# A block of two feed-forward parts around attention on one core: the mask of every second diagonal bank goes to VectorE, the last low part too, up products move between value products, the last chunk is stored by tile

**Profiler page.** How to read it: one execution, slowest core, us unless ns; L and a number is a source line. 1 busy time by engine, 2 the same in 40 slices (tenths; PEclk the granted TensorE clock), 3 DMA queues, 4 the chain that set the end, 5 groups by cost and what they waited for, 6 DMA issues and landing times. The chain is left out here.

```text
span 1265.3 us, 21731 instructions
## 1 busy us (share of the span) xinstructions
PE 1235.9 (98%) x8132; PEld 866.6 (68%) x8132; DVE 799.4 (63%) x1529; ACT 603.3 (48%) x938; POOL 381.9 (30%) x557
## 2 busy tenths in 40 slices
PE   9999999999999998999999999999988999999998
PEld 7988888888888865444444444444434998888997
DVE  6655565655555489888888888888842444444441
ACT  6455352625254230666666666766665223332222
POOL 3243342524241420223222222222222233322223
PEclk9999999999999998999999999999999999999999
DMA  8021110202020475656666455564021121111100
GB/s 300 1 83 38 47 63 22 75 9 84 5 80 17 103 156 75 107 101 95 98 100 110 85 87 87 88 103 75 22 60 43 51 53 34 42 41 38 49 17 17
DMA packets 85888, 87.41 MB, mean 69 GB/s; under 512 B 16396, under 2 KB 68620, under 8 KB 85516
## 3 DMA queue, kind: packets, MB, share of 16 engines
q1 hardware_dynamic: 85592, 86.01, 31.7%
q10 hardware_dynamic: 192, 0.02, 0.0%
HBM read 51.75 MB, written 33.84 MB: 68 GB/s over the span
## 5 line engine op out<-in xcount | busy, mean ns | idle before, releaser
L1425 DVE TENSOR_REDUCE part_mx<-bank 128x1 f32<-128x512 f32 (+2 forms) x576 | 364.2, 685 | 60.7 <-PE bank L1712 58.4
L1180 ACT ACTIVATE PT<-big 128x1024 f32<-128x1024 f32 (+3 forms) x384 | 298.2, 810 | 184.5 <-PE big L1731 183.9
L584 ACT ACTIVATE silu<-big 128x512 f32<-128x512 f32 x128 | 76.8, 600 | 276.9 <-PE big L526 259.1
L1712 PE MATMUL bank<-K,Q 96*128 96x128 bf16 (+2 forms) x1280 | 200.2, 265 | 2.4 <-DVE part_mx L1425 2.4
L1000 POOL TENSOR_SCALAR_AFFINE_SELECT PT<-PT 128x256 f32<-128x256 f32 x256 | 104.0, 409 | 312.2 <-ACT PT L1180 308.9
L1731 PE MATMUL big<-Q,K 99*128 99x512 bf16 (+3 forms) x768 | 189.0, 330 | 5.5 <-ACT PT L1180 3.8
L1712 PEld LDWEIGHTS bank<-K,Q 96*128 96x128 bf16 x1280 | 101.8, 98 | 113.4 <-DVE part_mx L1425 56.5
L1746 PE MATMUL bank<-PT,Vg 128*32 128x512 f32 (+3 forms) x1536 | 164.5, 500 | 1.8 <-ACT PT L1180 1.3
L548 PE MATMUL bank<-wd_h,gT_h 128*128 128x256 f32 x512 | 147.6, 288 | 5.4 <-POOL gT_l L671 5.4
L548 PE MATMUL bank<-wd_h,gT_l 128*128 128x256 f32 x512 | 144.5, 282 | 0.0
L548 PE MATMUL bank<-wd_l,gT_h 128*128 128x256 f32 x512 | 144.3, 282 | 0.0
(11 more groups left out here) (219 smaller groups left out, 2000.4 us busy)
## 6 DMA issues: line engine op xcount, KB each, us to landing
Q<-q_parts SPq DMA_DIRECT2D x192, 64.0 KB, 4.9
K<-k_parts SPq DMA_DIRECT2D x96, 128.0 KB, 5.2
v_groups<-va SPq DMA_DIRECT2D x32, 256.0 KB, 2.5
Vg<-v_groups SPq DMA_DIRECT2D x16, 512.0 KB, 7.9
o_groups<-Osb SPq DMA_DIRECT2D x32, 256.0 KB, 2.5
o_in<-o_groups SPq DMA_DIRECT2D x128, 32.0 KB, 1.8
o_in<-o_sums SPq DMA_DIRECT2D x128, 32.0 KB, 1.8
out<-X SPq DMA_DIRECT2D x8, 512.0 KB, 2.9
```

The lines of the kernel that those rows point to most:

```text
L584: act.activation(silu[:, j % 2, :], half(j % 2), ACT.Silu).then_inc(f.silu_done.sem, 1)
L1180: act.activation(PT[:, h0:h0 + 2, 0:w], st[:, :, 0:w], ACT.Exp, scale=SCALE).then_inc(p_done.sem, 1)
L1425: dve.tensor_reduce(part_mx[:, g % 2, col:col + (nh - 1) * CT + 1:CT, slot], s, AX.X, ALU.max).then_inc(ring_free.sem, 1)
L1712: last = pe.matmul(s[:, j * nk * P:(j + 1) * nk * P], Q[g][0:PARTS, qt // CT, h0 + j, qt % CT * P:(qt % CT + 1) * P], K[g][0:PARTS, h0 + j ...
```

**Old kernel.**

- median of 3 runs: 1265.41 us (1264.92 to 1268.54)
- the profiled execution: 1267.05 us, span 1265.3 us
- TensorE (PE) busy: 1235.9 us, 98%
- VectorE (DVE) busy: 799.4 us, 63%
- ScalarE (ACT) busy: 603.3 us, 48%
- GpSimd (POOL) busy: 381.9 us, 30%
- row maxima on VectorE, L1425: x576, 364.2 us, mean 685 ns
- last store from X, 512 KB each: x8, 2.9 us from issue to landing
- stores of 256 KB from Osb: x32, 2.5 us from issue to landing

**Task.**

```python
# x: (4, 1024, 256) f32; 16 heads of 16; 4 memories; feed-forward width 1024
x = x + 0.5 * ffn(layernorm(x))          # ffn: (silu(x Wg) * (x Wu)) Wd
x = x + attention(layernorm(x))
x = x + 0.5 * ffn(layernorm(x))

def attention(x):
    q, k, v = x @ w_q.T, x @ w_k.T, x @ w_v.T
    mem_out = retrieve(q, memories, memory_norms)        # linear attention, 4 memories
    scores = einsum('bhqd,bhkd->bhqk', q, k) * 16 ** -0.5
    local_out = softmax(where(causal, scores, -1e9)) @ v
    g = sigmoid(gate)
    return (g * mem_out + (1 - g) * local_out) @ w_o.T
```

**Patch.** The mask of the diagonal unit of every odd query tile is left out on TensorE (except for the first group and the first half of the second): VectorE adds the mask from SBUF and takes the maximum in one `tensor_tensor_reduce` per head, four of 128 columns for a bank, each with a result of one column, where one `tensor_reduce` of 512 columns stood. The sum is written back into the bank. These are 58 of 128 diagonal banks; the fixed order of the steps is computed with the same constants as before. In the first feed-forward part the low part of the last of eight pieces of a chunk moves from GpSimd to VectorE, and two copies of key parts on ScalarE move behind the last high part. In the last turn the transposes of the second part's first chunk move from step 8 to step 10, and its first pair of up products comes before the last value product, in two ring banks. The last chunk is stored in four pieces of 128 KB instead of one of 512 KB.

```diff
+def masked_by_dve(G, u):
+    in_front = G == 0 or G == 1 and u < NU0
+    return UNITS[u][5] == 3 and UNITS[u][0] % 2 == 1 and not in_front
...
-BEGIN = (2, 4, 8)
+BEGIN = (2, 4, 7, 10)
...
-            walk2.insert(walk2.index(("scores2", quad, 0)) if quad < NQ else -1, ("begin", phase))
+            walk2.insert(walk2.index(("scores2", quad, 0)), ("begin", phase))
+        walk2.insert(-1, ("begin", len(BEGIN)))
...
+        def up_bank(f, c, j):
+            if f.second and first(c) and j == 0:
+                return bank[3][:, :], bank[0][:, :]
+            return half(j % 2), half(2 + j % 2)
...
         def pe_ffn_up(pe, f, c, more):
-            for j in range(FK):
+            for j in range(1 if first(c) else 0, FK):
                 pe_up(pe, f, c, j)
...
# stores (SyncE)
-                    sp.wait_ge(ffn2.x_done.sem, ffn2.x_done.after(ffn2.down_at(c) + (CT - 1)))
-                    sp.dma_start(out_v[:, c * CT:(c + 1) * CT, :],
-                                 X[:, c * CT:(c + 1) * CT, :]).then_inc(ffn2.stored, 16)
+                    n = 1 if c == LAST else CT
+                    for t in range(0, CT, n):
+                        tiles = slice(c * CT + t, c * CT + t + n)
+                        sp.wait_ge(ffn2.x_done.sem, ffn2.x_done.after(ffn2.down_at(c) + t + n - 1))
+                        sp.dma_start(out_v[:, tiles, :], X[:, tiles, :]).then_inc(ffn2.stored, 16)
...
# first feed-forward part: GpSimd
-                    pool_lo(pool, ffn1, c, j)
+                    if j < FK - 1:
+                        pool_lo(pool, ffn1, c, j)
+                    else:
+                        pool.wait_ge(ffn1.lo_done.sem, ffn1.lo_done.after(c * FK + FK - 2))
+                        pool.wait_ge(last_lo, c + 1)
+                        pool.sem_inc(ffn1.lo_done.sem, 1)
...
# ScalarE
-                        elif j == 7:
-                            middle(k, 2)
-                            middle(k, 3)
...
                 if k >= 0:
                     norms_T(k)
+                    middle(k, 2)
+                    middle(k, 3)
...
# VectorE, after the eight pieces of a chunk
+                dve.wait_ge(ffn1.hi_done.sem, ffn1.hi_done.after(c * FK + FK - 1))
+                dve.tensor_tensor(gT[1][:, FK - 1, :], ffn1.gated[:, (FK - 1) % 2, :], gT[0][:, FK - 1, :].bitcast(F32),
+                                  ALU.subtract).then_inc(last_lo, 1)
                 if c < LAST:
                     dve_xT(dve, ln_f, c + 1, main_bank[0:2])
...
# VectorE, row_max
-                dve.tensor_reduce(part_mx[:, g % 2, col:col + (nh - 1) * CT + 1:CT, slot], s, AX.X,
-                                  ALU.max).then_inc(ring_free.sem, 1)
+                if masked_by_dve(G, u):
+                    for j in range(GH):
+                        last = dve.tensor_tensor_reduce(s[:, j, :], s[:, j, :], mask_f[:, :], 1.0, -3.0e38,
+                                                        ALU.add, ALU.max,
+                                                        part_mx[:, g % 2, col + j * CT:col + j * CT + 1, slot])
+                    last.then_inc(ring_free.sem, 1)
+                else:
+                    dve.tensor_reduce(part_mx[:, g % 2, col:col + (nh - 1) * CT + 1:CT, slot], s, AX.X,
+                                      ALU.max).then_inc(ring_free.sem, 1)
...
# TensorE, scores1 and the last turn
-                diag = kt == qt
+                diag = kt == qt and not masked_by_dve(b * GROUPS + g, u)
...
-                            elif a[0] == 2:
+                            elif a[0] == 3:
                                 pe_xT(pe, ln_f, CHUNKS, bank)
+                            elif a[0] == 4:
                                 pe.wait_ge(ln_f.xl_done, (CHUNKS + 1) * DK)
+                                pe_up(pe, ffn2, 0, 0)
```

More of the change, by code:

```diff
@@ L347, in build @@
             mask = sb("mask", [P, GH, P], BF16, r)
+            mask_f = sb("mask_f", [P, P], F32, r)
             part_mx = sb("part_mx", [P, 2, 2 * MX, SLOTS], F32, r)
@@ L364, in build @@
         up_in = {n: [sem(f"{n}{i}_in") for i in range(UP)] for n in ("wg", "wu")}
+        last_lo = sem("last_lo")
         consts, ident_ok, mask_ok = sem("consts"), sem("ident_ok"), sem("mask_ok")
+        mask_f_ok = sem("mask_f_ok")
         up_hi, up_lo = sem("up_hi"), sem("up_lo")
@@ L528, in products @@
             return last
+        def up_bank(f, c, j):
+            if f.second and first(c) and j == 0:
+                return bank[3][:, :], bank[0][:, :]
+            return half(j % 2), half(2 + j % 2)
         def pe_up(pe, f, c, j):
             i = c * FK + j
-            for w, dst, ready, free in ((wgs, half(j % 2), f.g_ready, f.silu_done),
-                                        (wus, half(2 + j % 2), f.u_ready, f.mul_done)):
+            g_bank, u_bank = up_bank(f, c, j)
+            for w, dst, ready, free in ((wgs, g_bank, f.g_ready, f.silu_done),
+                                        (wus, u_bank, f.u_ready, f.mul_done)):
                 pe.wait_ge(free.sem, free.after(i - 2))
@@ L583, in act_silu @@
             act.wait_ge(free.sem, free.after(i - 2))
-            act.activation(silu[:, j % 2, :], half(j % 2), ACT.Silu).then_inc(f.silu_done.sem, 1)
+            act.activation(silu[:, j % 2, :], up_bank(f, c, j)[0], ACT.Silu).then_inc(f.silu_done.sem, 1)
         def act_hi(act, f, c, j):
@@ L636, in dve_mul @@
             dve.wait_ge(f.lo_done.sem, f.lo_done.after(i - 2))
-            dve.tensor_tensor(f.gated[:, j % 2, :], silu[:, j % 2, :], half(2 + j % 2),
+            dve.tensor_tensor(f.gated[:, j % 2, :], silu[:, j % 2, :], up_bank(f, c, j)[1],
                               ALU.mult).then_inc(f.mul_done.sem, 1)
@@ L912, in ffn2_pair @@
                         store_sums(B - 1)
-                    sp.wait_ge(ffn2.x_done.sem, ffn2.x_done.after(ffn2.down_at(c) + (CT - 1)))
-                    sp.dma_start(out_v[:, c * CT:(c + 1) * CT, :],
-                                 X[:, c * CT:(c + 1) * CT, :]).then_inc(ffn2.stored, 16)
+                    n = 1 if c == LAST else CT
[3 more added lines that the diff above has]
+                        sp.dma_start(out_v[:, tiles, :], X[:, tiles, :]).then_inc(ffn2.stored, 16)
             for b in range(B):
                 ffn2_pair(b, b == B - 1)
-            sp.wait_ge(ffn2.stored, 16 * CHUNKS)
+            sp.wait_ge(ffn2.stored, 16 * (CHUNKS - 1 + CT))
         @block.gpsimd
@@ L972, in _ @@
             pool.memset(mask[:, :, :], 0.0).then_inc(mask_ok, 1)
+            pool.memset(mask_f[:, :], 0.0).then_inc(mask_f_ok, 1)
             pool.wait_ge(mask_ok, 1)
@@ L975, in _ @@
                                pattern=[[0, GH], [-1, P]], channel_multiplier=1).then_inc(mask_ok, 1)
+            pool.wait_ge(mask_f_ok, 1)
+            pool.affine_select(out=mask_f[:, :], in_=mask_f[:, :], compare_op=ALU.is_ge, fill=MASKED, base=0,
+                               pattern=[[-1, P]], channel_multiplier=1).then_inc(mask_f_ok, 1)
             pool.wait_ge(mask_ok, 2)
@@ L1190, in core_turn @@
                             act_proj(act, ffn2, 0)
-                        elif step == "begin" and a[0] == 2:
+                        elif step == "begin" and a[0] == 3:
                             act_xT(act, ln_f, CHUNKS, bank)
@@ L1466, in core_turn @@
                                 dve_norm(dve, ln_f, CHUNKS, 0)
-                            else:
+                            elif a[0] == 3:
                                 dve_xT(dve, ln_f, CHUNKS, bank)
@@ L1500, in _ @@
             start(START[(4 + BT) * EARLY:])
+            dve.wait_ge(mask_f_ok, 2)
             for b in range(B):
```

**Effect.**

| | before | after |
|---|---|---|
| median | 1265.76 us (1264.92 to 1268.54, 4 runs) | 1246.71 us (1245.83 to 1249.22, 4 runs) |
| the profiled execution | span 1265.3 us | 1246.30 us, span 1244.6 us |

What follows compares the result with a forecast made beforehand. The prediction took TensorE to bound the kernel between about 500 and 920 us, with VectorE the next limit. From 1265.4 us it took 5 (core), 3 (first feed-forward part), 3 (last turn) and 0.5 (last store): 1254 us, range 1244 to 1265.

Steps and rivals of the forecast that it cites:

- TensorE bounds the core, and VectorE is the next limit: Between about 500 and 920 us, TensorE is busy for all 30.00 us of a 30 us stretch, VectorE for 25.57.
- VectorE would take 1.2 to 1.5 us for a masked bank: In the core, four masked pieces replace a whole-bank read of 0.64 us; about 5 of 12.8 us are kept.
- the two engines would come out level: In 30 us of the core, TensorE would need 29.1 us and VectorE 28 to 29.2 us.
- TensorE would wait for a ring bank: In the core, with three banks in the ring, TensorE waits for VectorE, so about 5 of 12.8 us are kept.
- The first feed-forward part gives 3 us: TensorE waits 5.4 us in 8 waits for GpSimd's last low part; VectorE takes about half GpSimd's time: -3 us.
- The last turn gives 3 us: Waits for the normalized input and its low part, 1.5 and 1.6 us, are covered by value products: -3 us.
- The smaller last store gives 0.5 us: At the kernel's end, the smaller last store gives some -0.5 us.
- The strongest way to the other side: In the core, masked banks of 1.9 us make VectorE the limit; about 14 us lost, 1273 us; chance of slower 0.11.

**Why the prediction was right in direction and range, and which of its terms were off.**

The prediction said 1254 us, 11.5 us less than before, in a range of 1244 to 1265; the kernel took 1246.7 us, 19 us less. The main cause of the outcome is that TensorE, the bounding engine, lost 58 mask products of 0.22 us, 12.8 us in all, and that 8.2 us of those were kept in the core: with the mask alone put back on TensorE the core took 7.9 us more and the kernel 1255.5 us. Next come waits of TensorE that went, 7.0 us in the first feed-forward part and 4.7 in the last turn, and a last store that lands 1.2 us sooner. All four terms of the forecast were too small, so that their misses added up, and the result lies 2.7 us inside the lower end of the range.

- *TensorE bounds the core, and VectorE is the next limit.* Right. TensorE stayed busy for 29.96 of 30 us, and VectorE rose from 25.57 to 27.73.
- *VectorE would take 1.2 to 1.5 us for a masked bank, the two engines would come out level, and 5 of 12.8 us would be kept.* Mis-sized: 0.95 us a bank, because the read of a piece's result (142 ns) runs beside the next piece and pieces follow each other every 0.20 to 0.25 us. VectorE kept some 2 us in 30 free, and 8.2 us were kept. That TensorE would wait for a ring bank (one of the three banks in which it leaves scores for VectorE's row maxima) is right for most of what was lost: in each group of four heads two places grew, by 0.20 and 0.07 us, and with VectorE taking the plain maximum, no mask on either engine, the 0.20 us went, a group took 27.77 us instead of 27.98, the core 3.4 us less and the kernel 1243.4 us. The cause of the 0.07 us stays open.
- *The first feed-forward part gives 3 us of the 5.4 us that TensorE waits there, as VectorE takes about half of GpSimd's time for the low part of a chunk's last piece.* The wrong step. VectorE took 1.02 us against 1.29, not half, and yet the gain was 7.0 us. First, the wait was misread: seven of the eight waits, 5.0 us, are in this part, and even they are too small a measure. TensorE's records overlap, and from start to start the products of the last piece came 0.94 us after the one in front where 0.12 is the rule, with another 0.1 us for the start after the pause; product by product the seven places give 6.7 of the 7.0 us. Second, the prediction gave no weight to ScalarE's two copies, which the change moved behind the last high part (the rounded one, from which the low part is made): that part came 0.7 us earlier relative to the one before. Neither half does it alone: with the copies put back ahead of the high part the first part was 4.7 us longer (half of it at another wait, for a copy of memory norms that comes behind the high part), with the low part back on GpSimd 4.7, with both back 6.7.
- *The last turn gives 3 us from two waits, for the normalized input and its low part, that value products cover.* Right in mechanism, short by a third wait: the up products that moved ahead of the last value product also cover 1.3 us of waiting for the last exponential. With the last turn put back the kernel took 1252.3 us, and from the first output projection on it was 4.4 us longer, with all three waits back.
- *The smaller last store gives 0.5 us.* Mis-sized: from the start of the last product to the end it is 4.1 us before the change and 2.9 us after it, and 2.9 us in all six experiments, which kept the small store; no run put the store alone back. That the whole second part is only 0.5 us shorter in the changed kernel's trace hides this, as its products took some 0.6 us more there.
- *The strongest way to the other side, a masked bank of 1.9 us that makes VectorE the limit.* It didn't come: half of that was measured, 0.95 us.

**What to carry to other kernels.**

Where one engine bounds a stage and another is at 85%, work moved to the second pays until the banks between them run out of slack: price the moved work by the distance from one start to the next, not by the sum of the instructions' lengths. A wait that a profile shows is a lower bound where the engine's records overlap; measure it from start to start. If a wait ends with a chain over two engines, look at what stands ahead of the chain in both queues: shortening one alone may leave most of it.

**What the runs showed of the hardware.**

A subtraction of two SBUF tensors on VectorE is held up while GpSimd runs one of its own. The last low part of 128x512 took 0.69 us where GpSimd was idle (with ScalarE's two copies put back ahead of the high part), and 1.02 us in the changed kernel, where it ran beside 0.47 us of GpSimd's low part (301.83 to 302.30), while GpSimd's took 1.29 us as ever. The Trainium skill, "GPSIMD Engine Reference", section "Specifications", says that GpSimd's SBUF interfaces are shared with VectorE, with contention where a VectorE instruction has two SBUF inputs; the trace agrees, with 0.33 us more.

TensorE's granted clock falls at the start of the core to its lower level (0.50, that is 1.2 GHz), in the changed kernel at about 488 us, right behind a wait of 2.2 us for a row maximum of VectorE (TensorE was busy for 7.47 us from 480 to 490), and the length of that differs from run to run. First the changed kernel, then the one with the last low part back on GpSimd, where the same wait ends at 491.9 us (the clock is the third number from the end):

```profile
490.00:500.00 10.00, 9.43 (x42) 4.26 (x45) 7.45 (x15) 3.01 (x4) 1.92 (x5) 0.50 1.13 122
500.00:510.00 10.00, 10.00 (x79) 3.61 (x72) 7.94 (x21) 6.65 (x10) 3.49 (x9) 0.92 1.08 161
```
```profile
490.00:500.00 10.00, 7.53 (x44) 3.96 (x45) 9.82 (x20) 0.00 (x0) 0.70 (x2) 0.68 0.77 106
500.00:510.00 10.00, 9.44 (x76) 3.88 (x75) 7.88 (x22) 7.31 (x11) 4.37 (x12) 0.98 1.10 159
```

In the second the clock took away 3.4 us of full speed (0.32 + 0.02 of 10 us each) where it took 5.8 us here in the first, and 1.0 us more from 480 to 490. The stretch of the core holds about 2.4 us less in that execution than in the changed kernel's (425.8 against 428.2 us) though a group takes the same 27.98 us in both. That bears on the time of the kernel without a line of it having changed: seven runs of the kernel before took from 1265.05 us at a mean granted clock of 0.997 to 1270.29 us at 0.990, and the runs of the two experiments with the last low part on GpSimd, which spread over 5 and 7 us, are longer where the clock is lower; only one execution of each was profiled.
